# Twelve constant products per chunk on TensorE in the state-space and router stage

**Profile.** How to read it: one execution, slowest core, us unless ns; L and a number is a source line. 1 busy time by engine, 2 the same in 40 slices (tenths; PEclk the granted TensorE clock), 3 DMA queues, 4 the chain that set the end, 5 groups by cost and what they waited for, 6 DMA issues and landing times.

```text
span 1427.9 us, 27780 instructions
## 1 busy us (share of the span) xinstructions
PE 1351.1 (95%) x9670; PEld 1321.8 (93%) x9670; DVE 800.1 (56%) x2047; ACT 710.7 (50%) x1579; POOL 429.2 (30%) x406
## 2 busy tenths in 40 slices
PE   8999998999958877899999999999999999999997
PEld 8999997999957877899999999999999999999997
DVE  5688886777757786735435435435435435435432
ACT  4555555888847555535434435434434434434432
POOL 1467764111100567761111211111211122111111
PEclk9999999999996577899999999999999999999999
DMA  8950003000001123342322212212112202210000
GB/s 287 254 113 0 0 0 119 1 0 0 1 9 33 52 68 98 113 107 56 102 56 55 91 41 76 76 27 80 53 34 88 68 17 81 64 22 7 11 10 10
DMA packets 89390, 84.89 MB, mean 59 GB/s; under 512 B 39876, under 2 KB 80256, under 8 KB 89072
## 3 DMA queue, kind: packets, MB, share of 16 engines
q1 hardware_dynamic: 44496, 70.08, 15.7%
q0 software_dynamic: 44544, 13.22, 6.4%
q10 hardware_dynamic: 288, 0.79, 0.2%
HBM read 56.84 MB, written 32.56 MB: 63 GB/s over the span
## 4 chain that ended last, share of the span: by engine, by line
PE 58%; DVE 1%; ACT 1%; issue 0%; POOLq 0%; DVEq 0%
PE S L560 7%; PE S L561 7%; PE S L562 7%; PE O L916 7%; PE O L918 7%; PE O L917 7%; PE R L560 6%; PE R L562 6%; PE R L561 6%; PE X L834 1%; DVE hm L1558 0%; DVE mlo L1552 0%; POOLq L91 0%; ACT L1165 0%; ACT gl L1165 0%
## 5 line engine op out<-in xcount | busy, mean ns | idle before, releaser
L1676 POOL DMA_INDIRECT out_h<-ys,tix x72 | 152.1, 2113 | 640.9 <-ACT ys L1155 400.6
L1558 DVE TENSOR_TENSOR hm<-gl,S 128x374 f32<-128x374 f32 (+1 forms) x144 | 78.2, 543 | 333.9 <-ACT gl L1165 333.9
L916 PE MATMUL O<-wohi,mhi 128*124 128x256 f32 (+3 forms) x792 | 226.1, 285 | 3.5 <-DVE wolo L1500 3.1
L917 PE MATMUL O<-wolo,mhi 128*124 128x256 f32 (+3 forms) x792 | 223.3, 282 | 0.0
L918 PE MATMUL O<-wohi,mlo 128*124 128x256 f32 (+3 forms) x792 | 223.3, 282 | 0.0
L560 PE MATMUL S<-gxhi,whi 128*128 128x374 f32 (+3 forms) x576 | 193.3, 336 | 3.8 <-DVE hm L1558 3.8
L562 PE MATMUL S<-gxhi,wlo 128*128 128x374 f32 (+3 forms) x576 | 193.2, 335 | 0.0
L561 PE MATMUL S<-gxlo,whi 128*128 128x374 f32 (+3 forms) x576 | 193.2, 335 | 0.0
L560 PE MATMUL R<-gxhi,whi 128*128 128x374 f32 (+1 forms) x480 | 160.4, 334 | 0.0
L561 PE MATMUL R<-gxlo,whi 128*128 128x374 f32 (+1 forms) x480 | 160.0, 333 | 0.0
L562 PE MATMUL R<-gxhi,wlo 128*128 128x374 f32 (+1 forms) x480 | 160.0, 333 | 0.0
(11 more groups left out here) (250 smaller groups left out, 3291.5 us busy)
## 6 DMA issues: line engine op xcount, KB each, us to landing
wst<-in_w SPq DMA_DIRECT2D x16, 1368.0 KB, 8.8
wost<-in_wo SPq DMA_DIRECT2D x8, 1280.0 KB
xrows<-wst SPq DMA_DIRECT2D x1, 9275.0 KB, 47.9
pst<-in_patches SPq DMA_DIRECT2D x7, 864.0 KB, 6.0
out_h<-h SPq DMA_DIRECT2D x16, 276.0 KB
gr<-xrows SPq DMA_DIRECT2D x16, 258.8 KB
gr<-xrows SPq DMA_DIRECT2D x24, 128.4 KB
gr<-xrows SPq DMA_DIRECT2D x8, 256.7 KB
```

What stands on the lines that cost most here:

```text
L916: nc.tensor.matmul(o, lh, wohi[0:hn, i, :], start=i == 0, stop=False)
L917: nc.tensor.matmul(o, lh, wolo[0:hn, i, :], start=False, stop=False)
L1558: nc.vector.tensor_tensor(hm[i % 2][0:hn, 0:n], gl[i % 2][0:hn, 0:n], banks((S, R)[i % 2], n, hn)[:, 1, :], ALU.mult).then_inc(s["hm_done" ...
L1676: pool.indirect_dma_start(out=out, out_offset=bass.IndirectOffsetOnAxis(tix[j][0:a, t:t + 1], 0), in_=ys[t][0:a, :], in_offset=None, bound ...
```

**Timings so far.**

| what | us |
|---|---|
| median of 3 runs | 1435.68 |
| lowest and highest | 1431.71, 1439.69 |
| the profiled execution | 1429.67 |
| its span | 1427.9 |
| TensorE busy, matmuls | 1351.1 (95%) |
| VectorE busy | 800.1 (56%) |
| ScalarE busy | 710.7 (50%) |
| GpSimd busy | 429.2 (30%) |

**Reference program.**

```python
h = h + _L1_attn_ref(_layernorm(h), B_w, C_w, log_A, D_param)
h = h + _L1_ffn_ref(_layernorm(h), router_w, w0_kernel, w1_kernel, wo_kernel)

def _L1_attn_ref(x, B_w, C_w, log_A, D_param):
    A = jnp.exp(log_A)
    x_proj = jnp.einsum('bld,nd->bln', x, B_w)
    # hs[t] = A * hs[t-1] + x_proj[t]
    ...
    y = jnp.einsum('lbn,dn->bld', hs, C_w)
    return y + x * D_param

def _L1_ffn_ref(inputs, router_w, ...):
    logits = jnp.einsum('GSM,ME->GSE', x, router_w)
    dispatch, combine = _gating_top2(logits, C)
    ...
```

**Modification.**

`keep_streaming` issues n products of 256 columns from constant operands (part of the state input's weights against the state term's weights). Their result is never read: the next first product into the same bank overwrites it. In each step c above 3, six of them go into R behind the logits and in front of the router's transposes, and the wait for the normed rows now stands behind them. In every step of the stage, six go into the first bank of S at the end of the step, behind a wait for the scan of that step, so in front of the next step's `ln_transpose`. The calls of `router_transpose` behind the stage add none.

```diff
+        STEADY_R, STEADY_S = 6, 6
...
-            def router_transpose(c, dst=R):
-
-                pe.wait_ge(s["rows_done"], c + 1)
+            def keep_streaming(bank, n):
+
+                for _ in range(n):
+                    nc.tensor.matmul(bank[:, 0:D], bhi[:, 0, :], chi[:], start=True, stop=True)
+
+            def router_transpose(c, dst=R, stream=0):
+
                 if not (fixed(c) and c == 0):
                     pe.wait_ge(s["rx_done"], c)
+                keep_streaming(dst, stream)
+                pe.wait_ge(s["rows_done"], c + 1)
                 for t in range(TPC):
...
                 if live(c, 3):
-                    router_transpose(c - 3)
+                    router_transpose(c - 3, R, STEADY_R if c > 3 else 0)
+                pe.wait_ge(s["s_scan"], c + 1)
+                keep_streaming(S, STEADY_S)
 
             pipeline(ssm, NCH)
```

**Outcome.** New time over old: 1.0030, so close to no change.

| | us |
|---|---|
| before, median of 20 runs | 1435.47 (1431.45 to 1439.69) |
| after, median of 20 runs | 1438.20 (1435.57 to 1444.59) |
| ratio | 1.0030, 95% interval 1.0017 to 1.0042 |
| the profiled execution after, its span | 1436.25, 1434.4 |

The change made the kernel about 0.3% slower, and yet the granted clock that it was to raise did rise. The first rows are windows of the kernel after: the busy time of TensorE, its weight loads, VectorE, ScalarE and GpSimd, then the granted clock. The first two lines answer to the earlier trace rows; the last is the whole stage, from its first state product to the experts' first products.

A forecast was written before the change was run, and what follows sets the result against it. The prediction took a loop through TensorE, ScalarE and VectorE, with TensorE often at the lower clock, as the bound. Gains of 1.2 and 0.5 us less 0.8 net 0.9 us a step, 12 over thirteen: 1435.7 - 12 = 1424 us, range 1408 to 1440.

The forecast's parts named there:

- What bounds the stage: In this stage, a loop through TensorE, ScalarE and VectorE, one turn 9.2 us, TensorE's granted clock only 0.65 and 0.61.
- The price of the twelve products: Per step, twelve added products cost 1.4 us at full clock, 2.6 at the lower; charged 0.8 us after idle time.
- 0.4 us of idle time: TensorE's idle time before the norm transposes, claimed to take up part of the added products' cost.
- If the clock then stays up: Condition in each step: with dense products in its thin part, TensorE keeps the full clock, giving back 1.2 and 0.5 us.
- The gain: Per step at the full clock: twelve slow products give back 1.2 us, transposes and logits about 0.5 us.
- The floor: VectorE, busy 79% of a turn of the loop, was said to set a least turn near 7.5 us.
- 0.9 net: Net saving forecast per step of the stage, 0.9 us, or 12 us over thirteen steps.
- The named way to the other side: Clock still falls, added products run at the lower level on the loop in thirteen steps: 25 us more, about 1460 us.

**Why the prediction was wrong.**

The forecast was 1424 us; it came out at 1438.2, inside the range of 1408 to 1440 but slower than before, where faster was forecast.

**What bounds the stage.** A loop through TensorE, ScalarE and VectorE, with TensorE at the lower clock for much of it: right. The change did raise the granted clock of the stage, from 0.72 to 0.86, as forecast.

**The price of the twelve products, put at 0.8 us a step, was the term that decided.** It rested on 0.4 us of idle time ahead of the norm transposes that begin a step, read from one even step. Every second step from step 7 on also counts tokens and takes 12 us, and in these counting steps there is no such idle time: once VectorE has released the back transposes, TensorE's own work runs on to the next norm transposes, and every product added there lengthens the step. That stretch took 6.92 us before. With the twelve products it took 9.04 us in three of four, at the lower clock: 2.1 us dearer. Wholly at the full clock it took 6.52 us with them and 5.1 us without, so 1.4 us is the price there. In the even steps of the changed kernel they fill a wait for ScalarE and cost 0.3 us at most (5.47 us against 5.19 to 5.44). That is no property of even steps: with the products in the even steps alone these began at the lower level, and the same stretch took 5.56 to 6.08 us in four of them and 9.20 us in one, where before had 5.72.

**The main cause of the slower time** is therefore the products in the odd steps, above all the counting ones, where they stand on the path and mostly run at the lower clock. With these products left out, and those of the even steps kept, the kernel took 1434.5 us (ratio 0.9990, interval 0.9974 to 1.0007); with only the products of the odd steps it took 1446.3 us (1.0078, 1.0053 to 1.0104). The wait for the scan that the change puts at the end of each step stood in both. In the two profiles the stage grew by 3.5 us: the four counting steps by 5.5 us in sum (47.9 to 53.4) and steps 3 and 5 by 2.0, while the three even steps between the counting ones shrank by 1.2 us (26.7 to 25.6) and the rest of the stage by 2.8.

**"If the clock then stays up" did not hold in the counting steps.** It fell there in three of four. In the one shown, the back transposes behind a 2.6 us wait for VectorE still took 0.83 us, the full level; then came the counts, and among the skip products behind them the records grew from 0.29 to 0.43 us. The wait alone is not the reason: with 18 more products put into that wait the clock still fell in counting steps, one of which then took 8.94 us from the back transposes on where one that kept it took 6.52. Where it was kept through a whole pair, the products were free there, a pair being a counting step and the even step behind it: one, with the twelve products in both steps and the 18 in the wait, took 19.59 us, and two without the twelve in the counting step took 19.56 and 19.65. As far as these three pairs show, it is the fall of the clock that made the price count. What the chip looks for in such a stretch is left open.

The Trainium skill, "TensorE: Matmul & The Clock Gate", section "HAM oscillation — how this bites in real kernels", tells of a matmul loop whose clock falls in the wait between bursts, so that each burst starts slowly. The kernel before agrees: products of 0.29 us stand ahead of a 2.90 us wait, and back transposes of 1.48 us behind it. The kernel after does not: behind its 2.60 us wait they took 0.83 us, and the clock fell 2.3 us later, among products.

**The gain, put at 1.7 us a step (1.2 for products, 0.5 for transposes and logits), was too large over a pair, since VectorE takes part of it back.** In a counting step the back transposes wait for VectorE's low part of the norm (`xlo`) at either clock: 4.8 us after the norm transposes at the full level, 5.0 to 5.1 at the mixed level of before. So the faster state products there bring 0.2 to 0.3 us. The second part, at the full clock and without products, brings 1.8 (5.1 us against 6.92). But the even step behind it then waits for `xlo` in its turn: in the kernel with the twelve products in even steps and the 18 in the wait, its back transposes came 4.1 to 4.2 us after the norm transposes, where before had 3.5 to 3.7, and it took 9.6 to 9.7 us against 8.7 to 9.2. In the changed kernel, whose counting steps stayed long, the first part of the even steps did shrink, by 0.5 to 0.7 us.

**The floor, put at 7.5 us a step from VectorE's busy share, was too low.** It was taken from one even step, and 79% of its 9.2 us is 7.3; over a pair of the kernel before VectorE was busy 16.82 us, or 8.4 us a step. Busy time also leaves out the short gaps and the waits between dependent instructions. The three pairs that ran at the full clock nearly throughout (granted 0.91, 0.91 and 1.00), in two different kernels, all took 19.6 us, or 9.8 us a step, against 20.7 to 21.1 us a pair before. That leaves 1.3 us a pair, 0.65 us a step, and not the 0.9 net that was forecast. In one such pair VectorE was busy 16.8 us, waited 1.5 us, none of it for TensorE, and the other 1.4 us lie between its instructions. That VectorE's chain sets these 19.6 us is argued from this, and from pairs of equal length with and without the added products; no run with less work on VectorE shows it.

**The named way to the other side** (the clock falls, and the products run at the lower level on the loop) was the right mechanism in the wrong number of steps: 2.1 us in most counting steps rather than 1.9 us in all thirteen, with part of it paid back in the others, so 2.7 us in the median and not 25.

**What to carry to other kernels.**

Filler work that is to hold a clock belongs in a wait of that engine, found step kind by step kind: a loop whose steps alternate has to be read in both kinds, since the idle time of one kind may be the critical stretch of the other. Before paying for a higher clock, look at what releases the engine at the end of each stretch; where another engine does, the faster clock only lengthens the wait. Where the clock falls anyway, filler costs nearly twice: six products took 1.43 us there, 0.80 us at the full clock. And filler may not pay at all: of the six ways of placing it that were measured here, none was clearly faster than the kernel without (the lowest ratio is 0.9988, interval 0.9974 to 1.0003).

**What the runs showed of the hardware that was not expected.**

The same work, begun at the same clock, can keep it or lose it. In the kernel with the change and 18 products in the wait for `xlo`, two counting steps have the same 93 matmuls and both begin at the full level. The first was busy for 89% of its time at a granted clock of 1.00, the second for 91% at 0.81. Their rows give length, TensorE, its weight loads, VectorE, ScalarE and GpSimd busy, then the granted clock and DMA:

```profile
486.76:498.10 11.34, 10.09 (x93) 9.21 (x92) 9.54 (x45) 5.82 (x14) 7.32 (x7) 1.00 0.27 71
506.35:520.09 13.74, 12.51 (x93) 11.64 (x92) 11.29 (x53) 5.82 (x14) 9.60 (x9) 0.81 0.27 73
```

So neither a step's list of TensorE instructions nor its busy share tells which level it will get; what does was not found.

Executions of one program spread together with the clock. Twenty with the change went from 1435.57 us at a mean granted clock of 0.973 to 1444.59 us at 0.964. Ten of the kernel with products in even steps and 18 in the wait went from 1428.19 us at 0.974 to 1441.71 us at 0.965. In both, the longer executions are, nearly in order, those with the lower clock, and a comparison of such kernels needs its interval.
